# Passage from the first to the second round written out batch by batch, with three buffers

### What does this kernel compute?

```python
edge_attn_exp = jnp.exp(edge_attn - jnp.max(edge_attn))
attn_sum = jax.ops.segment_sum(edge_attn_exp.T, dst, num_segments=N)
attn_norm = edge_attn_exp / (attn_sum[dst].T + 1e-10)
out = jax.ops.segment_sum((attn_norm[..., None] * h[:, src]).transpose(1, 0, 2), dst, num_segments=N)
...
x = _layernorm(x + (out.reshape(N, 256) + x))      # 8 heads of 32 features
x = _layernorm(x + L1(x, edge_weight, ...))        # two rounds of aggregation
```

### Which lines change?

The passage runs over a written-out list `FINISH` of the same 26 batches, with three buffers of input and result. PE transposes straight from `sums`, and a matmul with a small constant matrix `den_mix` gives twice the denominator plus its guard, so that the rows are half of those before and the norm's epsilon is a quarter. POOL adds the input. VectorE works on three batches in one iteration.

```diff
     T0, T1 = 2, 4
+    FINISH = [Batch(b, b % 3, b // 3, b * T1 * P, T1, P) for b in range(FULL_TILES // T1)]
+    for t in range(FULL_TILES // T1 * T1, FULL_TILES + 1):
+        b = len(FINISH)
+        FINISH.append(Batch(b, b % 3, b // 3, t * P, 1, P if t < FULL_TILES else LAST_NODES))
+    assert len(FINISH) >= 6
+
+    def stored(sems, eng):
+
+        for s in range(3):
+            eng.wait_ge(sems[s], 16 * len(range(s, len(FINISH), 3)))
 
...
-        sums_tile = [take(T1 * D).rearrange("p (k n) -> p k n", k=KB) for s in (0, 1)]
-        x_res = [take(T1 * D).rearrange("p (t f) -> p t f", t=T1) for s in (0, 1)]
-        res1 = [take(T1 * D).rearrange("p (t f) -> p t f", t=T1) for s in (0, 1)]
-        heads_tile = [hot[s][:, 0:T1 * P] for s in (0, 1)]
+        x_res = [take(T1 * D).rearrange("p (t f) -> p t f", t=T1) for s in (0, 1, 2)]
+        res1 = [take(T1 * D).rearrange("p (t f) -> p t f", t=T1) for s in (0, 1, 2)]
...
-            def load_res(bt):
-                at_least(sp, p1_y, bt.b - 1)
+            for bt in FINISH:
+                at_least(sp, p1_y, bt.b - 2)
                 sp.dma_start(x_res[bt.slot][0:bt.rows, 0:bt.tiles, :], nodes(x, bt)).then_inc(p1_x[bt.slot], 16)
-            over_batches(sp, T1, load_res)
-
-            sp.wait_ge(p1_copied, 2 * batches(T1))
+
+            sp.wait_ge(p1_turned, len(FINISH))
...
+            pool.memset(den_mix[:, :], 0.0).then_inc(mix_step, 1)
+            pool.wait_ge(mix_step, 1)
+            pool.affine_select(out=den_mix[0:H, :], in_=den_mix[0:H, :], compare_op=ALU.not_equal, fill=2.0, base=0,
+                               pattern=[[-1, H]], channel_multiplier=1).then_inc(mix_ok, 1)
+            pool.memset(den_mix[REC:REC + 1, :], 2e-10).then_inc(mix_ok, 1)
+            pool.wait_ge(mix_ok, 2)
+            pool.memset(eps4_col[:, :], EPS / 4).then_inc(mix_ok, 1)
...
+            for bt in FINISH:
+                n, s, t = bt.rows, bt.slot, bt.tiles
+                y = res1[s][0:n, 0:t, :]
+                pool.wait_ge(p1_x[s], 16 * (bt.turn + 1))
+                pool.wait_ge(p1_att, bt.b + 1)
+                pool.tensor_tensor(y, x_res[s][0:n, 0:t, :], y, ALU.add).then_inc(p1_y, 1)
+            stored(p1_out, pool)
...
-            EARLY = 4 * T1 * P
+            EARLY = 2 * T1 * P
 
             def guard(n0, n1):
 
                 row = heads[REC:REC + 1, n0:n1]
                 act.activation(row, row, ACT.Exp, bias=pos_max[REC:REC + 1, 0:1]).then_inc(pos_ready, 1)
             guard(0, EARLY)
-            act.wait_ge(pos_ready, 2)
-
-            def copy_tile(bt):
-                at_least(act, p1_turned, bt.b - 1)
-                act.sem_inc(waited, 1)
-                n = (bt.tiles - 1) * P + bt.rows
-                act.activation(sums_tile[bt.slot][:, :, 0:n], sums3[:, :, bass.ds(bt.n0, n)], ACT.Copy).then_inc(p1_copied, 1)
-                act.activation(heads_tile[bt.slot][0:REC + 1, 0:n], heads[0:REC + 1, bass.ds(bt.n0, n)], ACT.Copy).then_inc(p1_copied, 1)
-                if isinstance(bt.b, int) and bt.b == 3:
-
-                    guard(EARLY, N)
-                    act.wait_ge(pos_ready, 3)
-
-            def root_var(var_ready, done):
+            guard(EARLY, N)
+
+            def root_var(var_ready, done, eps):
...
-            norm1 = (root_var(p1_var, p1_dev), scale_rows(res1, p1_shift, p1_row), store(p1_row, table2, res1, p1_out))
-
-            def finish_rows(bt):
+            norm1 = (scale_rows(res1, p1_shift, p1_row), store(p1_row, table2, res1, p1_out))
+            root_var1 = root_var(p1_var, p1_dev, eps4_col)
+            act.wait_ge(mix_ok, 3)
+            root_var1(FINISH[0])
+            for bt in FINISH:
+                if bt.b + 1 < len(FINISH):
+                    root_var1(FINISH[bt.b + 1])
                 for step in norm1:
                     step(bt)
-            over_batches_ahead(act, T1, copy_tile, finish_rows)
...
-            def turn_sums(bt):
-                pe.wait_ge(p1_copied, 2 * bt.b + 2)
-                at_least(pe, p1_y, bt.b - 1)
-                n, s = bt.rows, bt.slot
+            pe.wait_ge(R[0]["added"], GROUPS)
+            pe.wait_ge(mix_ok, 3)
+            for bt in FINISH:
+                n, s = bt.rows, bt.b % 2
+                at_least(pe, p1_att, bt.b - 1)
                 for t in range(bt.tiles):
+                    at = bt.n0 + t * P
                     for k in range(KB):
-                        pe.transpose(wide[s][0:n, t * D + k * P:t * D + (k + 1) * P], sums_tile[s][:, k, t * P:t * P + n], ident[:, :])
-                    mm = pe.transpose(banks[4 + s][0:n, t * (REC + 1):(t + 1) * (REC + 1)], heads_tile[s][0:REC + 1, t * P:t * P + n],
-                                      ident[0:REC + 1, 0:REC + 1])
+                        pe.transpose(wide[s][0:n, t * D + k * P:t * D + (k + 1) * P], sums3[:, k, at:at + n], ident[:, :])
+                pe.wait_ge(pos_ready, 2 if bt.b < 2 else 3)
+                for t in range(bt.tiles):
+                    at = bt.n0 + t * P
+                    mm = pe.matmul(banks[4 + s][0:n, t * H:(t + 1) * H], heads[0:REC + 1, at:at + n], den_mix[:, :],
+                                   start=True, stop=True)
                 mm.then_inc(p1_turned, 1)
-            over_batches(pe, T1, turn_sums)
...
             def attention(bt):
 
                 n, s, t = bt.rows, bt.slot, bt.tiles
-                k = bt.b * 4
-                hv = banks[4 + s][0:n, 0:t * (REC + 1)].rearrange("p (t r) -> p t r", t=t)
-                rcp = rcp_c[s][0:n, 0:t * H].rearrange("p (t h) -> p t h", t=t)
-                att = wide[s][0:n, 0:t * D].rearrange("p (a o) -> p a o", o=HD)
+                den = banks[4 + bt.b % 2][0:n, 0:t * H]
+                rcp = rcp_c[s][0:n, 0:t * H]
                 dve.wait_ge(p1_turned, bt.b + 1)
-
-                dve.tensor_copy(guard_c[s][0:n, 0:t], hv[:, :, REC]).then_inc(p1_chain, 1)
-                dve.wait_ge(p1_chain, k + 1)
-                dve.scalar_tensor_tensor(out=rcp, in0=guard_c[s][0:n, 0:t].unsqueeze(2).broadcast_to((n, t, H)), scalar=1e-10,
-                                         in1=hv[:, :, 0:H], op0=ALU.mult, op1=ALU.add).then_inc(p1_chain, 1)
-                dve.wait_ge(p1_chain, k + 2)
-                dve.reciprocal(rcp, rcp).then_inc(p1_chain, 1)
-                dve.wait_ge(p1_chain, k + 3)
-                dve.tensor_tensor(att, att, rcp_c[s][0:n, 0:t * H].unsqueeze(2).broadcast_to((n, t * H, HD)), ALU.mult).then_inc(p1_att, 1)
-
-            def residual(bt):
-
-                n, s, t = bt.rows, bt.slot, bt.tiles
+                dve.reciprocal(rcp, den).then_inc(p1_rcp, 1)
                 at_least(dve, p1_out[s], 16 * bt.turn)
-                dve.wait_ge(p1_x[s], 16 * (bt.turn + 1))
-                dve.wait_ge(p1_att, bt.b + 1)
-                dve.scalar_tensor_tensor(out=res1[s][0:n, 0:t, :], in0=x_res[s][0:n, 0:t, :], scalar=2.0,
-                                         in1=wide[s][0:n, 0:t * D].rearrange("p (t f) -> p t f", t=t),
-                                         op0=ALU.mult, op1=ALU.add).then_inc(p1_y, 1)
+                dve.wait_ge(p1_rcp, bt.b + 1)
+                dve.tensor_tensor(res1[s][0:n, 0:t, :].rearrange("p t (h o) -> p (t h) o", o=HD),
+                                  wide[bt.b % 2][0:n, 0:t * D].rearrange("p (a o) -> p a o", o=HD),
+                                  rcp.unsqueeze(2).broadcast_to((n, t * H, HD)), ALU.mult).then_inc(p1_att, 1)
+
+            def moments1(bt):
                 dve.wait_ge(p1_y, bt.b + 1)
-                moments(bt, res1, p1_chain, bt.b * 4 + 3, p1_var)
+                moments(bt, res1, p1_chain, bt.b, p1_var)
             shift1 = shift(p1_dev, p1_rstd, p1_shift)
 
-            def finish1(bt):
-                attention(bt)
-                if bt.slot == 1:
-
-                    shift1(bt._replace(b=bt.b - 1, slot=0, rows=P))
-                residual(bt)
-                if bt.slot == 1:
-                    shift1(bt)
-            over_batches(dve, T1, finish1)
-
-
-            dve.wait_ge(p1_turned, batches(T1))
-            dve.wait_ge(p1_copied, 2 * batches(T1))
+            for i in range(len(FINISH) + 2):
+                if i < len(FINISH):
+                    attention(FINISH[i])
+                if 0 < i <= len(FINISH):
+                    moments1(FINISH[i - 1])
+                if i > 1:
+                    shift1(FINISH[i - 2])
+
+
+            dve.wait_ge(p1_turned, len(FINISH))
```

More of the change, by code:

```diff
@@ L252, in build @@
         root_cols = sb("root_cols", [P, 3 * KB])
-        small = [sb(f"small{s}", [P, 96]) for s in (0, 1)]
+        small = [sb(f"small{s}", [P, 96]) for s in (0, 1, 2)]
+        den_mix = sb("den_mix", [33, H])
+        eps4_col = sb("eps4_col", [P, 1])
         REC = 32
@@ L322, in build @@
         x1_in = [take(D).rearrange("p (t f) -> p t f", t=1) for s in (0, 1)]
[L324 to L330, removed]
+        rcp_c = [small[s][:, 8:8 + T1 * H] for s in (0, 1, 2)]
```

(23 more changed lines are left out.)

### What does the profiler show before the change?

How to read it: one execution, slowest core, us unless ns; L and a number is a source line. 1 busy time by engine, 2 the same in 40 slices (tenths; PEclk the granted TensorE clock), 3 DMA queues, 4 the chain that set the end, 5 groups by cost and what they waited for, 6 DMA issues and landing times.

```text
span 6717.0 us, 95802 instructions
## 1 busy us (share of the span) xinstructions
PE 4523.7 (67%) x19770; PEld 2630.3 (39%) x19770; DVE 2938.3 (44%) x8885; ACT 1421.6 (21%) x3844; POOL 4757.5 (71%) x5001
## 2 busy tenths in 40 slices
PE   7567777767777646776777777776666666666665
PEld 5344444444444323444444444443333333333333
DVE  4555555555555474333333333334444444444444
ACT  1233333333333351111111111111111111111111
POOL 0677777777777507777777777776777777777776
PEclk9788888888888757888888887887777777777777
DMA  5344444444444353333333333333444444444443
GB/s 164 95 109 109 109 109 108 109 108 109 108 109 108 84 169 109 111 111 111 111 111 111 111 111 111 111 111 93 117 117 117 117 117 117 117 117 118 117 117 98
DMA packets 391354, 758.36 MB, mean 113 GB/s; under 512 B 137655, under 2 KB 231672, under 8 KB 391318
## 3 DMA queue, kind: packets, MB, share of 16 engines
q0 software_dynamic: 239136, 659.92, 35.0%
q10 hardware_dynamic: 70462, 52.75, 2.5%
q1 hardware_dynamic: 81720, 45.29, 2.4%
HBM read 704.52 MB, written 53.05 MB: 113 GB/s over the span
## 4 chain that ended last, share of the span: by engine, by line
PE 30%; POOL 28%; issue 21%; DMA 10%; DVE 8%; DVEq 2%; ACT 1%; ACTq 1%; POOLq 0%; SPq 0%
POOL work L537 28%; PE wide L883 24%; DMA work<-table,idx 9%; DVE hot L1399 2%; PE wide L1012 2%; DVEq L1163 1%; PE wide L895 1%; PE wide L857 1%; DMA table_dst<-work 1%; DMA table<-work 1%; PE wide L918 1%; DVE sums L1454 1%; DVE turned_top L1220 0%; DVE score L1210 0%; DVE leaky L1212 0%
## 5 line engine op out<-in xcount | busy, mean ns | idle before, releaser
L537 POOL DMA_INDIRECT work<-table,idx x4983 | 4724.2, 948 | 1767.8 <-issue 1654.3
L883 PE MATMUL wide<-work,hot 128*64 128x256 f32 (+1 forms) x9966 | 3205.8, 485 | 1177.0 <-DMA work<-table,idx 749.0
L883 PEld LDWEIGHTS wide<-work,hot 128*64 128x64 f32 x9966 | 1652.3, 175 | 2408.6 <-issue 1670.2
L1412 DVE TENSOR_TENSOR sums<-sums,wide 128x128 f32 x832 | 240.2, 289 | 1909.2 <-PE wide L895 1723.2
L618 ACT ACTIVATE group_sums<-wide 64x256 f32<-64x256 f32 (+1 forms) x1248 | 471.4, 378 | 2561.3 <-PE wide L883 2558.8
L1399 DVE TENSOR_SCALAR hot<-wide,rel_cols,heads 128x64 f32<-128x64 f32 x3322 | 862.7, 335 | 107.1 <-DVE sums L1412 103.9
L895 PE MATMUL wide<-ident,group_sums 64*128 64x64 f32 x2496 | 409.6, 244 | 199.1 <-ACT group_sums L618 175.1
L1233 DVE TENSOR_TENSOR work<-work,wide 128x1024 f32<-128x1024 f32 x416 | 481.3, 1212 | 2.4 <-ACT wide L646 2.4
L895 PEld LDWEIGHTS wide<-ident,group_sums 64*128 64x128 f32 x2496 | 247.4, 138 | 530.5 <-issue 503.0
L595 ACT ACTIVATE idx<-idx_cols 128x12 int32 (+1 forms) x420 | 86.5, 207 | 1335.5 <-DMA work<-table,idx 1314.7
L1012 PE MATMUL wide<-heads 128*91 128x256 f32 x1104 | 308.0, 402 | 8.7 <-DVE heads L1419 8.6
(11 more groups left out here) (128 smaller groups left out, 2751.0 us busy)
## 6 DMA issues: line engine op xcount, KB each, us to landing
work<-table,idx POOLq DMA_INDIRECT x4983
table<-work ACTq DMA_DIRECT2D x48, 264.0 KB, 2.4
heads<-table SPq DMA_DIRECT2D x137, 91.0 KB
table<-heads ACTq DMA_DIRECT2D x137, 91.0 KB
out<-heads ACTq DMA_DIRECT2D x137, 91.0 KB
work<-in_x SPq DMA_DIRECT2D x48, 256.0 KB, 2.7
work<-in_x SPq DMA_DIRECT2D x24, 512.0 KB, 3.5
table<-work ACTq DMA_DIRECT2D x24, 512.0 KB, 4.0
```

The lines of the kernel that those rows point to most:

```text
L537: pool.indirect_dma_start(gathered(blk.slot, widths[r])[0:blk.rows, c, :], None, tables[r], bass.IndirectOffsetOnAxis(ap=idx[blk.slot][0:b ...
L883: mm = pe.matmul(banks[2 + half][0:WINDOW, 0:widths[r]], hot[blk.slot][0:rows, c * WINDOW:(c + 1) * WINDOW], gathered(blk.slot, widths[r]) ...
L1412: dve.tensor_tensor(win, win, new, ALU.add).then_inc(R[r]["added"], 1)
```

### What were the times without the change?

| | |
|---|---|
| time, median of 3 runs | 6713.61 us (6709.79 to 6714.46) |
| profiled execution, its own time | 6719.56 us |
| its span | 6717.0 us |
| PE busy | 4523.7 us, 67% |
| VectorE (DVE) busy | 2938.3 us, 44% |
| ScalarE (ACT) busy | 1421.6 us, 21% |
| POOL busy | 4757.5 us, 71% |

### What happened to the run time?

Slower: a run takes 0.89% more time than it did.

| | before | after |
|---|---|---|
| time, median of 4 runs | 6711.70 us | 6771.66 us (6769.44 to 6773.27) |
| ratio | 1 | 1.0089, 95% interval 1.0071 to 1.0106 |
| profiled execution, its own time | 6719.56 us | 6773.27 us |
| its span | 6717.0 us | 6771.3 us |
| passage, from ScalarE's guard (start) to the load of the root's row (start) | 172.4 us | 226.3 us |

The kernel became slower by 60 us, interval 48 to 71 us. The two profiled spans differ by 54.3 us and the two passages by 53.9 us, so all but 0.4 us of what the profiles show lies in the passage. The passage is measured from the piece "ACT heads" at 2324.45 us (after: 2324.93) to the load by SP at 2496.87 us (after: 2551.21).

The account below looks back on a forecast made before the run. It took VectorE's wait for scaling and store, once per batch, to bound the passage: period 10.0 against 6.0 us, 21.5 x 4.0 = +86 us, less 4 us at the start; 6713.6 + 82 = 6796 us, range 6776 to 6816.

Parts of the forecast that it names:

- The change takes work off VectorE and ScalarE: Passage: two ScalarE copies, two small VectorE steps and the 1.16 us residual sum go; VectorE needs about 3.6 us per batch.
- one round trip through the store is paid per pair of batches: Passage before: two batches share one store round trip, starting every 11.98 us, so 6.0 us each.
- VectorE stands still for scaling and store once per batch: Passage after: the next weighting needs the buffer whose shift was just issued, so VectorE waits 6.4 us per batch.
- Scaling and store cost 6.4 us each time: Between shift and next weighting: scaling 2.1, store 4.2, 0.2 between; with VectorE's 3.6 the period is 10.0 us.
- some tenths: Stores in the passage: with fewer transfers beside it, a store could land some tenths of a us sooner.
- The start saves perhaps 4 us: Start of the passage: no copy before the first transposes, saving perhaps 4 us.
- The third buffer gives nothing: Passage after: VectorE's order ties each batch to a store, so the third buffer brings no gain.
- POOL's sum is hidden in the wait: Passage after: the residual sum on POOL runs within VectorE's 6.4 us wait for scaling and store.
- some tenths per batch: Passage after: POOL's sum running beside VectorE's statistics could add some tenths of a us per batch.
- PE's transposes are hidden too: Passage after: PE's transposes, like POOL's sum, are hidden and add no time.
- The rest of the kernel is unchanged: Outside the passage: no change in time.
- The strongest way to the other side: Passage: stores do not hold VectorE; period 4 us, 2 us less for 24 batches, about 6666 us; chance of faster 0.05.

### Why it was slower, and why the prediction missed by its size

**The cause of the outcome.** With three result buffers, the weighting of batch i+1 must wait until batch i-2 is stored, and VectorE issued the shift of batch i-2 right before it, with only a reciprocal of 0.34 us between. So nearly nothing of VectorE ran beside the scaling of 2.1 us and the store of 2.9 us that follow the shift, once per batch. The changed kernel idled 4.8 us there per full batch, 114.8 us in all, and a period grew from 6.0 to 8.8 us, for 20 periods. It is shown in two ways: with a fourth result buffer, paid for by one of the three input buffers, and the order kept, the period fell to 4.59 us and the kernel to 0.9938 of the time before; with three buffers kept and the shift moved ahead of the weighting (and ScalarE's scaling ahead of its next root), the period fell to 4.68 us and the kernel to 0.9934. The change itself stands at 1.0089.

The 20 periods cost 56.9 us more than before and the end of the passage 9.0 us more; the start gave 12.0 us back. That makes the 53.9 us by which the passage grew.

**What the prediction said, step by step.**

- *The change takes work off VectorE and ScalarE; VectorE needs about 3.6 us per batch.* Right: from a weighting's start to the end of the shift are 3.7 us, and 76.46 us of work for 20 batches is 3.8 us, against 106.12 us for 20.7 batches, 5.1 us, before.
- *Before, one round trip through the store is paid per pair of batches.* This reading was wrong, though no term hung on it, as the 6.0 us of a period were measured. The round trip stood in the chain of waits, but VectorE worked beside nearly all of it: it waited for a store up to 0.6 us per pair, and 3.4 us over ten pairs. With the loads cut to 16 KB, so that its stores landed 1.1 us sooner, the kernel before took 0.9996 of its time. VectorE's own instructions set its pace.
- *After, VectorE stands still for scaling and store once per batch.* Right, as above. That the order and not the amount of work decides is also seen from the kernel with the sum back on VectorE: 20.7 us longer in the passage, and still 4.8 us of waiting before each weighting.
- *Scaling and store cost 6.4 us each time, so a period is 10.0 us.* This is the step that failed, by its size. They cost 5.1 us, from the end of the shift at 2386.00 to the weighting at 2391.07, and a period was 8.8 us. The 4.2 us from the store's issue to VectorE's start were taken from the kernel before, where loads of 512 KB ran beside the stores; in the changed kernel they are 2.9 us. With the loads of the kernel before cut to 16 KB, its stores land in 2.9 us too, instead of 4.0. The prediction named this and gave it "some tenths"; it was 1.3 us per period. Over the 20 periods that is 23 us less growth than forecast (57 against 80 us), the largest part of the 28 us by which the forecast growth (82 us) exceeds that of the passage (54 us). With this term at its measured size the forecast would have been about 6772 us; the other 5 of the 28 us are the start and the end of the passage, below. The measured time, 6771.7 us, lies 4 us below the range, which allowed for less than this.
- *The start saves perhaps 4 us, as nothing is copied before the first transposes.* Too small, by 8 us. The first weighting does begin 4.1 us sooner after the guard, but the fourth begins 12.0 us sooner. Before, VectorE stood still for 8.54 us behind the long guard on ScalarE; it is part of the 13.3 us of idle time that the groups by line before show ahead of the reciprocal at L1331, waiting for ScalarE's root. No run changed this alone, so it is read from the two timelines only. The end of the passage went the other way: it grew by 9.0 us, where the 1.5 periods beyond the 20 had been given 6.
- *The third buffer gives nothing.* Right with this order only: the same three buffers gave a period of 4.68 us once the order was changed.
- *POOL's sum is hidden in the wait.* Not there: its 2.35 us ended as the wait began (2385.97 and 2386.00 us). They ran beside VectorE's statistics, which took what they had taken, but the step of the shift waited for the sum's end and took 0.58 us instead of 0.16. The prediction had "some tenths per batch" for such an effect, outside its sum; it was 0.4 us per period, about 8 us over 20, against the 1.2 us per period of VectorE that the move saved. With the sum on VectorE the period was 9.75 us.
- *PE's transposes are hidden too.* Right after the first three batches: VectorE waited 8.1 us for PE in the whole passage, all of it there.
- *The rest of the kernel is unchanged.* Right: 53.9 of the 54.3 us lie in the passage.

The strongest way to the other side, stores that do not hold VectorE, a period of 4 us and 6666 us, did not happen in the change. Both repairs came close to it: their ratios, 0.9938 and 0.9934, would be 6670 and 6667 us from the 6711.7 us before. That they come so near is in part luck, as their periods were 4.6 and 4.7 us and the rival left out the 12 us of the start.

### What carries over to other kernels?

When a loop is staggered over batches, write down for every buffer wait which instruction of the same engine began the chain that ends it, and how many instructions lie between the two. Here a third buffer whose release began right before its next use left VectorE idle once per batch, while a new order or one more buffer took 95 us off the passage. A transfer's landing time belongs to the traffic beside it: if the change spreads transfers out, the old latency may be too long, as 4.2 us were for 2.9 here, and the sum should be done with a lower one too. A large idle time in the rows of before (here 13.3 us, of which 8.54 were in one place) should be looked up in the timeline before a term is given to the stretch it lies in.

### What did the runs show of the hardware?

Two effects were larger than expected.

A small VectorE instruction waited for a POOL instruction. In the changed kernel's timeline POOL's sum ran from 2383.62 to 2385.97 us, and the step of the shift, issued beside it with two inputs in SBUF, ended at 2385.99:

```profile
2383.62 2.35 POOL L584 TENSOR_TENSOR work<-work 128x1024 f32<-128x1024 f32 x1 [6.46 <-DVE work L1364]
2384.94 0.38 DVE L1340 BATCH_NORM_AGGREGATE small<-small 128x2 f32<-128x6 f32 x4
2385.23 0.14 DVE L1348 RECIPROCAL small<-small 128x4 f32<-128x4 f32 x1
2385.35 0.30 ACT L734 ACTIVATE small<-small,eps_col 128x4 f32<-128x4 f32 x1 [6.06 <-DVE small L1340]
2385.41 0.58 DVE L1350 SCALAR_TENSOR_TENSOR small<-small 128x4 f32<-128x4 f32 x1
```

It took 577 ns in the mean of the steady part, and 162 ns both where it was moved away from the sum and where POOL had no sum. The statistics, with one input, ran beside the sum at 411 ns against 414 ns before. The Trainium skill, "SBUF — State Buffer", section "SBUF: two separate sides", says that VectorE and GpSimd share a pair of ports as an exclusive lock, taken also by a VectorE instruction with two SBUF inputs when the GpSimd instruction reads SBUF, and that the loser waits for the whole instruction; the trace agrees, with 0.58 us beside the sum against 0.16 us without it.

A store of 512 KB landed in 4.0 us with loads of the same size beside it (the kernel before, 178 GB/s of mean traffic). It landed in 2.9 us with loads of 16 KB in their place, and also in the changed kernel, where a load had run for 2.1 us when the store began (115 GB/s). The Trainium skill, "DMA: Bandwidth & Descriptors", section "Latency and other measured facts", says that a lighter load on the device memory makes the fixed part of a transfer smaller; the trace agrees in direction, with 1.1 us between the two, but it tells neither the fixed part from the transfer itself nor the memory's load from the sharing of the DMA engines.
